# The down projection of routed experts: three 128-column products into one PSUM region, one operation to write the result

**Profile.** The page is one execution under the profiler, slowest core; times in us unless marked ns, Lnnn a source line. Parts: engine busy times, 40 slices in busy tenths (PEclk is TensorE's granted clock), DMA queues, the critical chain, the costliest instruction groups (busy, mean ns, idle before and its releaser), DMA issues.

```text
span 656.1 us, 18661 instructions
## 1 busy us (share of the span) xinstructions
PE 536.0 (82%) x5043; PEld 416.9 (64%) x5044; DVE 518.0 (79%) x1509; ACT 409.9 (62%) x958; POOL 346.5 (53%) x353
## 2 busy tenths in 40 slices
PE   1877989898788876467999999999988999899640
PEld 1555556566566554146788888888877886666440
DVE  2478787788778788787799999999889997799433
ACT  2777666566666555475767677676655676888500
POOL 5123677777777777672000000000777777888874
PEclk9998898898998989669999999999989999999865
DMA  8574555555545535324233333333444543645322
GB/s 248 162 212 143 164 168 168 185 187 193 187 162 162 195 116 170 103 71 129 79 88 96 88 88 88 88 96 88 125 111 128 133 132 95 168 132 132 88 65 64
DMA packets 102755, 86.94 MB, mean 132 GB/s; under 512 B 11390, under 2 KB 82963, under 8 KB 102723
## 3 DMA queue, kind: packets, MB, share of 16 engines
q1 hardware_dynamic: 94242, 69.03, 35.0%
q0 software_dynamic: 8480, 17.53, 9.4%
HBM read 53.50 MB, written 28.18 MB: 124 GB/s over the span
## 4 chain that ended last, share of the span: by engine, by line
POOL 35%; PE 32%; DVE 13%; issue 13%; ACT 4%; DMA 2%; SPq 0%; POOLq 0%; DVEq 0%; ACTq 0%
POOL work L472 23%; POOL expert_rows L446 9%; PE ps L1307 6%; PE ps L1143 5%; PE ps L1291 4%; PE ps L1310 3%; PE ps L1293 3%; PE ps L1292 3%; POOL rs L430 2%; DVE work L653 2%; PE ps L1111 2%; PE ps L1280 2%; DVE work L663 1%; DMA bt_row<-in_L_gnn_b_t_dram 1%; DVE stats L676 1%
## 5 line engine op out<-in xcount | busy, mean ns | idle before, releaser
L472 POOL DMA_INDIRECT work<-expert_out,y_idx x128 | 151.3, 1182 | 196.9 <-DMA expert_out<-y_sb 158.2
L616 ACT ACTIVATE adj_sb<-ps,b 128x256 f32<-128x256 f32 x312 | 122.6, 475 | 77.0 <-PE ps L1293 63.3
L446 POOL DMA_INDIRECT expert_rows<-xr,idx x128 | 134.3, 1049 | 64.6 <-issue 35.6
L1307 PE MATMUL ps<-w,h_hi 128*128 x624 | 107.1, 273 | 6.6 <-DVE h_lo L1050 6.1
L1050 DVE TENSOR_TENSOR h_lo<-adj_sb,h_hi 128x1024 f16<-128x1024 f32 x78 | 95.6, 1225 | 2.7
L1291 PE MATMUL ps<-xb,w 128*128 128x256 f16 x312 | 85.9, 275 | 3.0 <-issue 1.4
L1310 PE MATMUL ps<-w,h_lo 128*128 x624 | 85.9, 219 | 0.0
L1293 PE MATMUL ps<-xb,w 128*128 128x256 f16 x312 | 85.6, 274 | 0.0
L1292 PE MATMUL ps<-xb,w 128*128 128x256 f16 x312 | 85.6, 274 | 0.0
L1247 PE MATMUL ps<-w,h_hi 128*128 128x128 f16 x256 | 49.9, 235 | 22.4 <-DVE h_lo L877 22.2
L1143 PE MATMUL ps<-w_gnn,work 128*128 128x384 f32 x128 | 65.5, 598 | 1.2 <-DVE work L695 1.2
(11 more groups left out here) (166 smaller groups left out, 1203.7 us busy)
## 6 DMA issues: line engine op xcount, KB each, us to landing
adj_sb<-in_adj_dram SPq DMA_DIRECT2D x16, 1024.0 KB, 5.8
rows_sb<-expert_rows SPq DMA_DIRECT2D x78, 128.0 KB
expert_out<-y_sb SPq DMA_DIRECT2D x78, 128.0 KB
work<-in_x_dram SPq DMA_DIRECT2D x32, 256.0 KB, 2.9
x_all<-work SPq DMA_DIRECT2D x16, 256.0 KB, 3.6
xn_t<-xc SPq DMA_DIRECT2D x16, 256.0 KB, 6.0
xcb<-xn_t SPq DMA_DIRECT2D x16, 256.0 KB, 3.2
out_dram<-x_all SPq DMA_DIRECT2D x16, 256.0 KB, 2.4
```

The lines of the kernel that those rows point to most:

```text
L446: pool.indirect_dma_start(rows, bass.IndirectOffsetOnAxis(ap=idx[:, p, j:j + 1], axis=0), xr[:, p, j % T].rearrange("p h d -> p (h d)"), N ...
L472: pool.indirect_dma_start(yg[:, r, j], None, ys[g], bass.IndirectOffsetOnAxis(ap=y_idx[:, g, n:n + 1], axis=0)).then_inc(gathered[r], 16)
L616: last = act.activation(h_sb[:, q, c, 0:BLK], ps[:, 2 * q + c // 2, (c % 2) * BLK:(c % 2 + 1) * BLK], ACT.Gelu, bias=b1[:, bass.ds(e * FC ...
L1307: pe.matmul(ps[:, 4 + q, 2 * s * D:2 * (s + 1) * D], h_hi[:, q, c, s * P:(s + 1) * P], w, start=(c == 0 and s == 0), stop=False)
```

**Timings so far.**

- median time of 3 runs (658.44 to 663.4): 659.08 us
- span of the profiled execution: 656.1 us
- TensorE busy: 536.0 us, 82%
- VectorE busy: 518.0 us, 79%
- GpSimd busy: 346.5 us, 53%
- from 400 to 450 us: TensorE busy / VectorE busy: 50.00 us / 45.96 us
- granted TensorE clock in that stretch: 1.00
- first add of y (L1058) / second add (L1060), mean: 423 ns / 424 ns
- matmuls of L1307 in those 50 us (8 in a block): 136
- weight loads of L1291 that sat idle on "issue", 330 to 560 us: 4.9 us in 21 waits
- first / last gather (L472) starts: 458.6 / 647.7 us
- share of GpSimd in the chain that ended last: 35%

**Task.**

```python
x = x + gnn(layernorm(x), adj, W_t, b_t, W_h, theta)      # x: (16, 512, 128)
z = layernorm(x)
shared = gelu(z @ W1s + b1s) @ W2s + b2s                  # 128 -> 512 -> 128
rw = softmax(z @ Wr)                                      # 8 experts
topw, topi = top_k(rw, 2); topw = topw / sum(topw)
h = gelu(einsum('bsd,edf->bsef', z, W1p) + b1p)
priv = einsum('bsef,efd->bsed', h, W2p) + b2p
return x + shared + sum over the two chosen experts of topw * priv
```

**Change tried.** The down projection's product of h_hi with the two halves of the weights was one matmul of 256 columns (L1307), whose results lay side by side in PSUM; VectorE added the two halves in two operations. Now the three products are three matmuls of 128 columns that accumulate in one region, in the order that the shared expert uses at L1247 to L1249. One VectorE operation adds the bias and writes y. A block has 24 matmuls in the down projection where it had 16.

```diff
                 dve.wait_ge(down_done, k + 1)
                 if not first:
                     dve.wait_ge(y_saved[q], 16 * turn)
-                o = ps[:, 4 + q].rearrange("p (s h d) -> p s h d", s=2, h=2)
-                dve.tensor_tensor(y_half[:, q], o[:, :, 1], b2[:, bass.ds(e, 1), :].to_broadcast([P, 2, D]), ALU.add).then_inc(y_part, 1)
-                dve.wait_ge(y_part, k + 1)
-                dve.tensor_tensor(y_sb[:, q], o[:, :, 0], y_half[:, q], ALU.add).then_inc(y_done, 1)
+                o = ps[:, 4 + q, 0:2 * D].rearrange("p (s d) -> p s d", s=2)
+                dve.tensor_tensor(y_sb[:, q], o, b2[:, bass.ds(e, 1), :].to_broadcast([P, 2, D]), ALU.add).then_inc(y_done, 1)
...
-                o = ps[:, 4 + q].rearrange("p (s h d) -> p s h d", s=2, h=2)
                 for c in range(FC):
                     w = w2[:, bass.ds(e, 1), c].rearrange("p a h d -> p (a h d)")
                     for s in range(BLK // P):
-                        pe.matmul(ps[:, 4 + q, 2 * s * D:2 * (s + 1) * D], h_hi[:, q, c, s * P:(s + 1) * P], w,
-                                  start=(c == 0 and s == 0), stop=False)
-                    for s in range(BLK // P):
-                        last = pe.matmul(o[:, s, 0], h_lo[:, q, c, s * P:(s + 1) * P], w[:, 0:D],
-                                         start=False, stop=(c == FC - 1 and s == BLK // P - 1))
+                        o = ps[:, 4 + q, s * D:(s + 1) * D]
+                        hh, hl = h_hi[:, q, c, s * P:(s + 1) * P], h_lo[:, q, c, s * P:(s + 1) * P]
+                        pe.matmul(o, hh, w[:, 0:D], start=(c == 0 and s == 0), stop=False)
+                        pe.matmul(o, hh, w[:, D:2 * D], start=False, stop=False)
+                        last = pe.matmul(o, hl, w[:, 0:D], start=False, stop=(c == FC - 1 and s == BLK // P - 1))
                 last.then_inc(down_done, 1)
```

More of the change, by code:

```diff
@@ L173, in build @@
         y_sb = sb("y_sb", [P, 2, 2, D])
-        y_half = sb("y_half", [P, 2, 2, D])
         xcb = sb("xcb", [P, 2, 2, S], F16)
@@ L194, in build @@
         rows_in, y_saved, rows_turned, xb_out = sem2("rows_in"), sem2("y_saved"), sem("rows_turned"), sem("xb_out")
-        up_done, h_done, split_hi, split_done, down_done, y_part, y_done = (
-            sem("up_done"), sem("h_done"), sem("split_hi"), sem("split_done"), sem("down_done"), sem("y_part"), sem("y_done"))
+        up_done, h_done, split_hi, split_done, down_done, y_done = (
+            sem("up_done"), sem("h_done"), sem("split_hi"), sem("split_done"), sem("down_done"), sem("y_done"))
         xcb_in, out_saved, gathered = sem2("xcb_in"), sem("out_saved"), [sem(f"gathered{r}") for r in range(RING)]
```

**Estimate beforehand.** The prediction took TensorE's pace to block 47, then GpSimd's gathers, as the bound. Loop edge 2.3 us more, last add 0.4 us less and columns at most 1.9 us were summed as about 1 us more: 660 us, range 655.5 to 668.

**Effect.** Run time went up by 2.5%.

The kernel takes 676.96 us where it took 658.76 us in the same runs (medians of four each). The ratio over the runs is 1.0253, with a 95% interval of 1.0212 to 1.0295; the two medians alone give 1.0276. It is slower by 2.5%.

A forecast was written before the change was run, and what follows sets the result against it.

The forecast's parts named there:

- The end is set by the first gather: GpSimd's first gather waits until the first 47 blocks are stored; its 128 gathers then run nearly without a break.
- The columns stay: TensorE's down projection: six 128-column products take 0.33 to 0.34 us a chunk, against 0.33 us before.
- VectorE's saved add: VectorE loses a 0.42 us add per block, about 33 us over 78 blocks, nearly all idle; 0.4 us reaches the end.
- The gap at TensorE's loop edge: Shorter last matmuls cover less of the 0.16 us issue gap: 0.1 us in each of 23 iterations, 2.3 us.
- The sum is about 1 us more: Net of the prediction's terms for the whole kernel: about 1 us slower, giving 660 us.
- the 1.9 us allowed for the columns: TensorE's down projection up to block 47: at most 0.01 us x 4 chunks x 47 blocks.
- The strongest way to a slower time: TensorE's instruction issue becomes the pace: 0.2 us a block, gathers 9.4 us later, 668 us; slower by over 1%: 0.23.
- The gathers keep their length: GpSimd's 128 gathers after block 47 run nearly without a break to the end; no lengthening was counted.

**Why the prediction was wrong.**

The prediction was 660 us, within 1% of before; the kernel takes 676.96 us.

**The main cause.** TensorE stands idle at the edge of the expert loop, once in two blocks, because too little work is in its queue to cover its sequencer's way around the loop. That way (branch 0.22 us, load of the experts' numbers 0.31 us, index arithmetic, first addresses) takes 1.56 to 1.61 us. Before the change 17 queued matmuls, about half of them 256 columns wide, covered 1.35 us; after it 14 matmuls of 128 columns cover 0.74 us. The gap from one matmul's start to the next grows from 0.21 to 0.87 us, and a pass of two blocks from 5.86 to 6.57 us. Up to block 47, on which GpSimd's first gather of the results waits, that is 15.3 of the 18.6 us lost in the profiled execution. No other part of the loop is left to explain it: over the edges from 340 to 450 us of the kernels before and after and of six variants, the mean gap runs from 0.20 to 0.89 us, and a pass without it takes 5.66 to 5.70 us in all eight.

Two things in the change shrink what the queue holds at the edge. With 24 short matmuls but as few computed addresses as before, 17 were queued again, worth 0.93 us, and a pass took 6.33 us. With the matmuls of before and the extra address computations, 9 were queued, worth 0.68 us, and a pass took 6.54 us. Both together give 6.57 us, so their costs do not add: the first alone brings two thirds of the loss, the second nearly all of it. With the change in the blocks ahead of the edge alone a pass took 6.50 us, with it in the other blocks alone 6.08 us. Of that difference 0.15 us are a longer load into a register, whose reason stays open; the rest is the place in the loop.

Point by point:

- *The end is set by the first gather, which waits for block 47, and the gathers from there on.* Right: 15.3 us late at the first gather stayed to the end.
- *The columns stay, and a 128-column matmul costs 0.055 us from start to start also with a new weight load each time.* Right: 433.83 to 433.89 us in the loop after, and 1.34 us for a down projection that took 1.32. The Trainium skill's page "TensorE: Matmul & The Clock Gate", section "Back-to-back issue gap", gives about 81 ns for a sustained stream of load and matmul at 128 columns; this trace has 55 to 56 ns, and the measurement decides.
- *VectorE's saved add does not reach the end, but for 0.4 us.* Right in the main: its y operation waits 67.3 us for TensorE, and with VectorE's two adds kept and TensorE's side changed alone the pass was 6.58 us. The 0.4 us itself was not measured.
- *The gap at TensorE's loop edge grows by 0.1 us a pass, 2.3 us in all.* This step failed. It grew by 0.66 us a pass, and the first gather came 15.3 us later. The mechanism was named, shorter matmuls covering less of the edge, but the 0.1 us was an estimate without a row behind it, and the computed addresses had no part in it. All 17 queued matmuls count, not the last few: 17 short ones are worth 0.93 us where 17 of the form of before were worth 1.35, 0.42 us less; and the computed addresses keep the queue from being full, 0.19 us more (0.93 to 0.74 us). TensorE's busy time, 50.00 of 50 us before, hid the gap that was there already, since a matmul's own length (0.22 us) reaches across 0.21 us.
- *The sum is about 1 us more.* The stated terms give a little more: 2.3 less 0.4 is 1.9 us, and up to 3.8 us with the 1.9 us allowed for the columns. The miss is not in this sum but in the term for the edge.
- *The strongest way to a slower time was issue with register-addressed weights, at 0.2 us a block and 668 us, with a chance of 0.23 for all slower ends.* The computed addresses are one half of the cause, but issue did not become the pace: between the two blocks of a pass TensorE has no gap (431.01 to 431.07 us in the trace after). They act at the loop edge alone, by leaving less in the queue. The loss was 0.35 us a block, half of 0.71, and the range ended at 668 us, below the result.
- *The gathers keep their length.* Not quite: they were busy 3.3 us longer. In the run with short matmuls and fixed low-half addresses it was 11.0 us, and there the trace shows how a gather stretches:

```profile
480.92 1.78 DVE L1017 SCALAR_TENSOR_TENSOR x_all<-work,wb,x_all 128x128 f32<-128x128 f32 x6
...
481.53 0.95 POOL L471 DMA_INDIRECT work<-expert_out,y_idx  x1 [0.30 <-issue]
...
485.53 1.23 DVE L1049 TENSOR_TENSOR h_lo<-adj_sb,h_hi 128x1024 f16<-128x1024 f32 x1
485.92 1.94 POOL L471 DMA_INDIRECT work<-expert_out,y_idx  x1 [0.30 <-issue]
486.71 0.42 DVE L1057 TENSOR_TENSOR y_sb<-ps,b 128x256 f32<-128x256 f32 x1
487.06 0.69 DVE L1047 CAST h_hi<-adj_sb 128x1024 f16<-128x1024 f32 x1
```

  A gather that runs beside VectorE's row-wise adds (L1017) takes 0.95 us, one that runs across the split of h (L1049 and L1047) 1.94 us. The 56 gathers of this run that met no part of a split took 0.95 us in the mean, the longest of them 1.07 us. The Trainium skill's page "SBUF — State Buffer", section "SBUF: two separate sides", says that a DMA issued from GpSimd cannot write its descriptors while VectorE runs an operation in a two-port mode; these rows agree with it in that the long gather ends 0.11 us after the cast (487.86 and 487.75 us), but the mode itself shows in no row. How the gathers fall against VectorE differs between runs (1168 to 1268 ns in the mean), and what makes it differ was not isolated.

With the measured terms the sum closes: 656.1 + 15.3 + 3.3 = 674.7 us, the profiled execution.

**What to carry to other kernels.**

Where a hardware loop runs TensorE at its limit, look at the loop edge, and do so by the starts of its matmuls, as its busy time does not show a gap of 0.2 us. Count what its sequencer does there (branch, register loads, index arithmetic, computed addresses) and compare it with the streaming time of the matmuls that can be queued by then. Equal columns in shorter matmuls cover less of that edge, and every further weight slice at a computed address is another stop of the sequencer on the way to it. Keeping wide matmuls with shared addresses in the block ahead of the edge costs nothing in columns: with the change in the other block alone a pass took 6.08 us, not 6.57. No run here tried to close the gap of 0.21 us that the kernel had before.

**What the runs showed of the hardware.**

- When the sequencer left the loop after being held up, 17 matmuls, each with its weight load, had not started. It was 17 with wide and short ones mixed (the kernel before) and with short ones alone (fixed low-half addresses). The Trainium skill's page "Advanced Engine Details and Errata", section "Engine Queue Depths", gives TensorE a depth of 64; no more than 17 pairs, 34 instructions, were found to be waiting at the edge here.
- On TensorE's sequencer a computed address takes 46 ns, and where nothing holds them up these operations follow each other at 0.124 to 0.134 us, whether one or five matmuls stand between them (the kernel after, 432.26 to 433.03 us).
- The compare and branch at the loop's end took 218 ns. The Trainium skill's page "Advanced Engine Details and Errata", section "Control Flow Timing", gives about 108 ns; the measurement decides.
- The load of one number from SBUF into a register of TensorE took 303 to 307 ns in five of the kernels, 322 ns in one (299 to 356), and 453 and 474 ns in two (medians), on the path of the loop edge. Why it differs stays open.
